# Handing the second layer norm of one token half into the output projection of the next, piece by piece

**Profiler page.** One profiled execution on the slowest core, in us unless ns is written; L12 is line 12 of the kernel. 1 busy time (PEld: TensorE's weight loads), 2 busy tenths in 40 slices (PEclk: granted clock), 3 DMA queues, 4 the chain that ended last, 5 costly groups with the idle time before them and its releaser, 6 DMA issues.

```text
span 7399.6 us, 83249 instructions; the slowest of 8 cores (7370.7 to 7399.6 us)
## 1 busy us (share of the span) xinstructions
PE 6681.6 (90%) x31316; PEld 3021.6 (41%) x31316; DVE 1179.4 (16%) x1925; ACT 1008.1 (14%) x1777; POOL 960.7 (13%) x1813
## 2 busy tenths in 40 slices
PE   4777757999999898999999989999999889899999
PEld 1333223444444443444444444444444444344444
DVE  2111112000111223100021122200011212300000
ACT  2111211000001122000001123100010113100000
POOL 1011111222110011111110001111110001111100
PEclk8888878999999999999999999999999999999999
DMA  4345975887782236222242125322243214422233
GB/s 91 85 87 115 182 165 131 153 154 153 157 200 84 71 103 188 79 74 78 86 134 101 62 86 181 106 76 77 73 133 120 72 53 157 150 77 75 79 103 118
DMA packets 376474, 826.82 MB, mean 112 GB/s; under 512 B 48277, under 2 KB 157078, under 8 KB 373014
## 3 DMA queue, kind: packets, MB, share of 16 engines
q0 software_dynamic: 208016, 528.66, 30.1%
q1 hardware_dynamic: 168070, 292.83, 12.1%
HBM read 773.38 MB, written 199.95 MB: 132 GB/s over the span
## 4 chain that ended last, share of the span: by engine, by line
PE 79%; DMA 11%; DVE 4%; issue 3%; ACT 1%; SPq 1%; POOL 1%; DVEq 0%; ACTq 0%; POOLq 0%
PE psA L533 27%; PE psB L533 24%; PE psD L533 13%; PE psC L533 12%; DMA STG<-xt 3%; DMA STG<-x1s 3%; DMA WB<-wg 2%; DMA WQKB<-wqk 1%; DVE KVB L793 1%; SPq L599 1%; DMA LNB<-xt 1%; DMA WB<-wos 1%; DVE LNB L939 1%; PE psT L742 1%; ACT KF L729 1%
## 5 line engine op out<-in xcount | busy, mean ns | idle before, releaser
L533 PE MATMUL psA<-LNB,WGT 128*128 128x512 bf16 x2752 | 631.1, 383 | 12.9 <-DMA WGT<-wgates 5.0
L533 PE MATMUL psC<-LNB,WGT 128*128 128x512 bf16 x2752 | 629.1, 382 | 10.1 <-DVE MG L1050 10.1
L533 PE MATMUL psB<-LNB,WUP 128*128 128x512 bf16 x2752 | 622.0, 379 | 3.2 <-DMA WUP<-wup 3.2
L533 PE MATMUL psD<-LNB,WUP 128*128 128x512 bf16 x2752 | 622.0, 379 | 0.0
L533 PE MATMUL psA<-LNB,WQKB 128*128 128x512 bf16 x2048 | 490.3, 395 | 124.9 <-DMA WQKB<-wqk 88.9
L533 PE MATMUL psB<-LNB,WQKB 128*128 128x512 bf16 x2048 | 462.9, 379 | 0.0
L533 PE MATMUL psA<-HID,WDN 128*128 128x512 bf16 x1892 | 418.2, 381 | 11.5 <-DVE MD L1108 7.7
L533 PE MATMUL psB<-HID,WDN 128*128 128x512 bf16 x1892 | 415.5, 379 | 0.0
L533 PEld LDWEIGHTS psA<-LNB,WGT 128*128 128x128 bf16 x2752 | 270.4, 98 | 345.2 <-issue 25.2
L533 PEld LDWEIGHTS psC<-LNB,WGT 128*128 128x128 bf16 x2752 | 270.0, 98 | 341.7 <-issue 20.5
L533 PEld LDWEIGHTS psB<-LNB,WUP 128*128 128x128 bf16 x2752 | 268.4, 98 | 329.7 <-issue 3.7
(11 more groups left out here) (203 smaller groups left out, 6567.3 us busy)
## 6 DMA issues: line engine op xcount, KB each, us to landing
WDN<-wdowns POOLq DMA_DIRECT2D x96, 704.0 KB, 6.8
WQKB<-wqks SPq DMA_DIRECT2D x96, 512.0 KB, 4.7
WB<-wgs POOLq DMA_DIRECT2D x96, 512.0 KB, 5.0
WB<-wos POOLq DMA_DIRECT2D x96, 512.0 KB, 6.2
WGT<-wgates POOLq DMA_DIRECT2D x129, 288.0 KB, 3.3
WUP<-wups POOLq DMA_DIRECT2D x129, 288.0 KB, 3.2
WGT<-wgates POOLq DMA_DIRECT2D x129, 256.0 KB, 3.0
WUP<-wups POOLq DMA_DIRECT2D x129, 256.0 KB, 2.9
```

The costliest lines, as they stand in the source:

```text
L533: last = e.matmul(psum_ap, l, r, start=(i == 0), stop=(i == n - 1))
```

**Old kernel.**

| what | value |
|---|---|
| timed runs | 7415.08 and 8003.65 us (median 7709.36) |
| profiled execution, its own time | 7401.13 us |
| its span on the slowest core | 7399.6 us (all cores 7370.7 to 7399.6) |
| PE busy | 6681.6 us, 90% of the span |
| DVE busy | 1179.4 us, 16% |
| ACT busy | 1008.1 us, 14% |
| POOL busy | 960.7 us, 13% |
| mean granted TensorE clock, cores | 0.967 to 0.971 of full speed |
| share of PE on the chain that ended last | 79% |
| PE idle before L883, whole span | 149.8 us, 148.9 of it released by ACT (XSQ, L917) |

**Task.**

```python
def layer(x):
    x = x + attn(_layernorm(x))
    x = x + ffn(_layernorm(x))          # the second layer norm
    return x

def attn(h):
    qkv = silu(h @ w_qkv.T)             # 2048 -> 3 * 2048
    a = lightning_attn(q, k, v, slope)  # state carried over blocks of 256
    out = rms_norm(a, norm_w)
    gate = sigmoid(h @ w_gate.T)
    return gate * out @ w_out.T         # the output projection

def ffn(h):                             # 2048 -> 5504 -> 2048
    w = top2_router_weights(h)          # 8 LoRA experts of rank 8
    gate = h @ W_gate + lora(h) + expert_lora(h, w)
    up = h @ W_up + lora(h) + expert_lora(h, w)
    hidden = silu(gate) * up
    return hidden @ W_down + lora(hidden) + expert_lora(hidden, w)
```

**Patch.**

`emit_out` gets a flag that makes it return the eight layer-norm operations of its half rather than issue them. The call for half 0 returns them, and the call for half 1 takes them as work to issue between its output tiles, one ahead of each of the first eight tiles. The four pieces that half 0 itself takes in keep their places (ahead of tiles 4, 6, 8 and 10). The layer norm of half 1 is issued as before.

```diff
--- before.py
+++ after.py
@@ -873,7 +873,7 @@
                 return []
             return pieces
 
-        def emit_out(tt, inject=()):
+        def emit_out(tt, inject=(), inj_start=4, inj_step=2, defer_ln2=False):
             inj = list(inject)
 
             def emit_l2stat(oc):
@@ -887,7 +887,7 @@
                 p.step("pe", l2fn, reads=[x1cb[oc], B[xs], B["ONESB"]],
                        writes=[B["psQK"], B["psD"]])
             for oc in range(c.FC):
-                if inj and oc >= 4 and oc % 2 == 0:
+                if inj and oc >= inj_start and (oc - inj_start) % inj_step == 0:
                     inj.pop(0)()
                 if oc % 2 == 0:
                     wbn = ("WB0", "WB1", "WB2", "WB3")[efg_seq[0] % 4]
@@ -930,25 +930,35 @@
                     0, True, mrow=0, rrow=3)
             rows_cast(0, 3)
             fq = c.FC // 4
+            ln2p = []
             for a in range(4):
                 dsta = T["LNB"][:, a * fq:(a + 1) * fq, tt, :]
                 x1a = T["X1B"][:, a * fq:(a + 1) * fq, :]
                 mba = T["MBF"][:].unsqueeze(1).broadcast_to([128, fq, TTW])
                 rba = T["RBF"][:].unsqueeze(1).broadcast_to([128, fq, TTW])
-                p.step("dve", lambda e, dsta=dsta, x1a=x1a, mba=mba:
-                       e.tensor_tensor(dsta, x1a, mba, ALU.subtract),
-                       reads=x1cb[a * fq:(a + 1) * fq] + [B["MBF"]],
-                       writes=[lnbb[tt]])
-                p.step("dve", lambda e, dsta=dsta, rba=rba: e.tensor_tensor(
-                    dsta, dsta, rba, ALU.mult),
-                    reads=[B["RBF"], lnbb[tt]], writes=[lnbb[tt]])
+
+                def mksub(dsta=dsta, x1a=x1a, mba=mba, a=a, tt=tt):
+                    p.step("dve", lambda e, dsta=dsta, x1a=x1a, mba=mba:
+                           e.tensor_tensor(dsta, x1a, mba, ALU.subtract),
+                           reads=x1cb[a * fq:(a + 1) * fq] + [B["MBF"]],
+                           writes=[lnbb[tt]])
+
+                def mkmul(dsta=dsta, rba=rba, tt=tt):
+                    p.step("dve", lambda e, dsta=dsta, rba=rba:
+                           e.tensor_tensor(dsta, dsta, rba, ALU.mult),
+                           reads=[B["RBF"], lnbb[tt]], writes=[lnbb[tt]])
+                ln2p += [mksub, mkmul]
+            if defer_ln2:
+                return ln2p
+            for fn in ln2p:
+                fn()
         emit_gate(0)
         emit_rows_p(0)
         if c.TT > 1:
             emit_gate(1)
             pieces = emit_rows_p(1, defer=True)
-            emit_out(0, inject=pieces)
-            emit_out(1)
+            ln2p = emit_out(0, inject=pieces, defer_ln2=True)
+            emit_out(1, inject=ln2p, inj_start=0, inj_step=1)
         else:
             emit_out(0)
```

**After the run.** Change in run time: -0.38%.

The ratio of the time after to the time before is 0.9962, with a 95% interval of 0.9944 to 0.9981: the kernel became faster by 0.38%, or 28 us of 7401.13 (14 to 41 us by the interval). The profiled execution took 7375.86 us, with a span of 7374.3 us on its slowest core; before it was 7401.13 and 7399.6 us.

A forecast was written before the change was run, and what follows sets the result against it. PE was taken to bound the stretch, except for its wait where half 1's output projection begins. 23.0 us of waiting, some 6 us of slow clock and 3 us in the first chunk made about 32 us; forecast 7373 us, range 7345 to 7404.

The forecast's parts named there:

- mechanism: Start of half 1's output projection: first residual add starts after one piece, not eight, some 9 us earlier, covering PE's wait.
- each tile of TensorE leaves room for one 1.22 us piece: Half 1's output projection: a PE tile takes 3.62 us, so DVE has room for one 1.22 us operation and its add.
- The waiting: PE's waits at the statistics matmul, last three chunks: 7.79, 7.84 and 7.34 us given back, 23.0 us in all.
- The slow clock: Group of 16 matmuls after each wait, last three chunks: 2.4 us or a little less saved in each, some 6 us.
- The step that failed: Last three chunks: removed waits and slow clock counted in full as gain, about 29 us.
- the way to a slower kernel: Every chunk: earlier transfers collide with weight loads, interleaved operations delay adds; near 7420 us; slower by over 2%: chance 0.02.
- The first chunk: PE waits seven times in 80 us, 33.2 us, mostly for staged inputs; most gain becomes another wait, 3 us counted.

**Why the prediction was right in its mechanism and 4 to 7 us too high in its sum.**

**The main cause.** The kernel is 0.38% faster because VectorE's eight normalizing operations of half 0 no longer stand, all eight, ahead of the first residual add of half 1. Before, the statistics chain (5.6 us on VectorE and ScalarE) and the eight operations (10.4 us, 1.33 us from start to start) came one after the other. In the last chunk the first add so began 16.0 us after half 1's first matmul (6315.46 to 6331.49 us), and its square had ended, and TensorE gone on, 2.3 us later. TensorE had three tiles of work to do meanwhile, 10.5 us. It stood still for the rest, 16.0 + 2.3 - 10.5 = 7.8 us. On this core the wait was 7.3 to 7.8 us in each of the last three chunks, on the mean of all cores 7.5 us, and none of it is left at that place after the change on any core. With four operations ahead of the add from half 0 and one more handed in ahead of it, the wait was 3.8 us on the mean, and with the eight left out altogether the stretch took 67.9 us against 69.1 us with them handed in. So the wait is set by the number of operations ahead of that add.

**It is where the operations stand, not that they are split.** The prediction argued that each tile of TensorE leaves room for one 1.22 us piece. That is true, but was not needed: with one operation ahead of tile 0 and the other seven in a row ahead of tile 3, the stretch took 68.7 us, no more than with one per tile (69.1). The block there takes 9.1 us. TensorE's work on three tiles, about 11.2 us there with the statistics matmuls between them, covers all but 0.4 us of the block and the add and square behind it, as long as the statistics chain isn't in front of it as well.

**The waiting: right in size.** Forecast were 23.0 us over three chunks. The idle time put down to the copy and the square fell from 8.6 to 1.4 us in a stretch, 3 x 7.3 = 21.8 us.

**The slow clock: right in size.** Forecast were some 6 us. The stretch less its idle time fell from 65.7 to 63.7 us, 3 x 2.1 = 6.2 us.

**The step that failed: nothing was taken off for the three later chunks.** The prediction booked the removed waits and the slow clock of these chunks, 29 us, as gain in full, and put the waits that would come in their place at nothing; transfers that collide with weight loads it named only as the way to a slower kernel. The measured gain of the three chunks is 3 x 7.2 = 21.6 us. Waits for reloaded weights rose from 1.9 to 3.9 us in a stretch, 5.9 us in three, and the other idle time by 0.5 us; 21.8 + 6.2 - 5.9 - 0.5 = 21.6. The long wait had hidden most of them: while TensorE stood still, the reloads caught up.

The rows after, last chunk, core 4, show how a reload comes late. The POOL rows are the instructions that issue a transfer, with GpSimd's idle time before them; the PE rows are the groups that read these weights.

```profile
6297.53 1.06 POOL L605 DMA_DIRECT2D WB<-wos  x2 [5.76 <-DMA WB<-wos]
...
6306.44 3.61 PE L533 MATMUL psC<-ATT,WB 128*128 128x512 bf16 x16 [1.08 <-DMA WB<-wos]
...
6306.85 0.54 POOL L605 DMA_DIRECT2D WB<-wos  x1 [6.00 <-DMA WB<-wos]
...
6308.18 0.54 POOL L605 DMA_DIRECT2D WB<-wos  x1 [0.79 <-DVE STG L910]
...
6316.07 3.40 PE L533 MATMUL psB<-ATT,WB 128*128 128x512 bf16 x15 [1.69 <-ACT XSQ L917]
```

The reload issued at 6297.53 has landed by 6306.44, 8.9 us later, and tile 2 waits 1.08 us for it. The next one is issued only then, at 6306.85, after GpSimd has waited 6.00 us: two neighbouring weight buffers share bytes with one feed-forward weight tile, and by the kernel's bookkeeping the load of the second waits until that of the first has landed. Tile 4 needs it and starts 9.2 us later, 1.69 us late. The profile puts this wait down to ScalarE's square, but a projection group reads no square; what is left for it to wait for is the weights, and the last landing of this reload in the trace is at 6315.61 us. (The row has 15 of the 16 matmuls; with the missing one in front, the group started near 6315.86 us and the wait was about 1.5 us.) Two tiles take TensorE 7.8 us, so one reload behind the other at 9 us each can't keep up there. Of the four weight buffers taken in turn, the second and the third wait in this way for the one before them; the fourth and the first don't. Before the change, in the last chunk of core 0, tile 4 came after the long wait and the slow group and started without a wait of its own. The Trainium skill, in "DMA: Bandwidth & Descriptors", section "Anatomy of one DMA — SWDGE (gpsimd) path", says that a semaphore wait happens on the issuing sequencer before dispatch. The trace agrees: GpSimd issued nothing in those 6.00 us.

With the weights issued one pair of tiles sooner in both kernels, the change is worth 74.0 - 63.9 = 10.1 us in a stretch, 7.8 us of waiting and 2.2 us of slow clock. That is the forecast 29 us in three chunks, and a little more; without it, 7.2 us is what reaches the end. So the gain that is missing from the sum was lost in waits for reloads. About half of the longer reload wait or more is TensorE that comes sooner to weights which come no sooner. Up to 1.0 us of the 2.0 us may be the handed-in operations, since leaving them out took the wait from 3.9 to 2.8 us; but with all eight present and seven of them in a row it was 3.1 us, and up to 0.3 us more with waits at tile 4 that the profile puts down to VectorE's normalizing, which that tile doesn't read; so their share is not settled, and how they would do it was not tried. Sooner issue moved a reload both ahead of two input loads and further from the reload before it; which of the two does more was not separated.

**The first chunk: of the size forecast, and not better known than that.** Forecast were 3 us; its stretch fell by 3.4 us, from 135.4 to 131.9. Single cores differ by 7 us there, and the same first chunk took 137.7 and 130.8 us in the kernels before and after whose later chunks reload sooner, so the mean itself moves by 1 to 2 us from run to run of the same code. TensorE waited seven times in 80 us after as before, 32.9 against 33.2 us, so the wait moved from one tile to others. Even with the eight operations left out the stretch was 130.3 us, 5 us below before. What held it up was the staged inputs, as the prediction said: in the same 80 us VectorE's residual adds waited for them 54.4 us in seven waits before, and 60.0 us in eight after. That they come late because of the weight traffic was not tested.

**The total.** The sum forecast was 32 us. The stretches gave 25.0 us, the slowest core's span 25.3 us, and the ratio, 0.9962, stands for 28 us of the profiled 7401.13, or 7373 us, with an interval (14 to 41 us) that holds all three. The time forecast was 7373 us too, but that it was met so closely is luck: 7401.13 - 32 makes 7369 us, and no step of the prediction takes the other 4 us off, while the step above counted 7 us too many. A slower kernel through earlier transfers that collide with weight loads (forecast as the strongest other way, near 7420 us) did not come. The reloads took back 6 of 28 us, and not because transfers are at their limit: with the same transfers issued one pair of tiles sooner no reload wait was left. The change is within 2%, as was given a chance of 0.97.

**What to carry to other kernels.**

Add up everything that stands ahead of the first instruction which frees a buffer or feeds the bottleneck, the chain of small dependent steps as well as the long block, and set the sum against how far the bottleneck can run ahead; what exceeds it is the wait, and moving just that much past the first few tiles is enough, split or not. Before a removed wait is booked as gain, look for the transfers that catch up during it: a load issued only when the one before it has landed needs a lead longer than the bottleneck takes per load. Shortening a wait of TensorE without removing it may give back the wait and little of the slow clock behind it.

**What the runs showed of the hardware.**

The price of the lower clock hardly went by the length of the wait. Over the eight cores and chunks 2 to 4 the wait before the statistics matmul was 7.5 us on the mean and the next group of 16 matmuls took 5.56 us (4.70 to 6.15). With four operations handed in the wait was half as long, 3.75 us, and the group took 5.18 us; in 22 of 24 places it took 4.57 to 6.17 us and in two the 3.62 us of full clock. Behind waits of nearly the same length the group so varied by 1.5 us; what decides it was not looked into. The busy time in three windows of the kernel before, last chunk: the wait, the first 4 us after it, and two later groups (window, its length, busy time of the engines, PEclk as a share of full speed, share of the DMA engines, GB/s).

```profile
6323.00:6334.00 11.00, 3.21 (x15) 1.31 (x14) 9.74 (x10) 1.74 (x4) 0.83 (x2) 0.78 0.38 127
6334.60:6338.60 4.00, 4.00 (x11) 1.45 (x10) 0.00 (x0) 0.89 (x2) 2.68 (x5) 0.50 0.48 111
6341.00:6348.00 7.00, 7.00 (x34) 3.12 (x32) 1.17 (x2) 2.30 (x4) 1.43 (x3) 1.00 0.68 228
```

The same windows with four operations handed in, where TensorE stood still for 3.19 us instead of 7.79:

```profile
6309.00:6316.00 7.00, 3.81 (x18) 1.54 (x17) 6.69 (x8) 1.40 (x3) 1.07 (x2) 0.89 0.55 192
6316.40:6320.40 4.00, 4.00 (x11) 1.41 (x10) 2.12 (x3) 1.65 (x3) 2.15 (x4) 0.50 0.65 211
6323.00:6330.00 7.00, 7.00 (x34) 3.14 (x32) 0.96 (x2) 2.30 (x4) 0.45 (x1) 1.00 0.76 256
```

In both the granted clock is 0.50 (1.2 GHz) after the wait and 1.00 (2.4 GHz) later, and the first group takes 6.04 and 6.08 us where it takes 3.62 at full clock. It fell already before TensorE went on (0.78 and 0.89 as the mean of the window that ends with the wait).

The Trainium skill, "TensorE: Matmul & The Clock Gate", section "Wait — 56ns, not 53.3ns?", gives 426.7 ns from one 512-column matmul to the next at the low clock. The trace agrees: the weight loads of the slow group start 0.42 to 0.43 us apart.

```profile
6335.01 0.15 PEld L533 LDWEIGHTS psA<-ATT,WB 128*128 128x128 bf16 x1 [0.28 <-issue]
...
6335.43 0.15 PEld L533 LDWEIGHTS psA<-ATT,WB 128*128 128x128 bf16 x1 [0.28 <-issue]
...
6335.86 0.15 PEld L533 LDWEIGHTS psA<-ATT,WB 128*128 128x128 bf16 x1 [0.28 <-issue]
```

Not expected either: with the weights reloaded sooner the stretch took 63.90 to 63.91 us on all eight cores in all three chunks, while it spread from 66.6 to 73.5 us after the change. Nearly all of that spread between cores and chunks was in the reload waits and what followed them.
